# Order of messages and additions in an edge pass, and one-hots by four compares instead of one

## The diff under test

The one-hots of all three passes are made by four compares of 128 columns, each against one column of destinations, instead of one compare of 512. In the equivariant pass a turn has the order message part, two additions, message part, two additions, message part, one-hots, instead of an addition before each part and one behind the last.

```diff
 def one_hot(dve, s, onehot, b, half):
 
-    four = [P, 4, P]
-    return dve.tensor_tensor(onehot[:, 4 * half:4 * half + 4], broadcast(s["iota"][:], four, 1),
-                             broadcast(s["dstS"][:, bass.ds(4 * b, 4)], four, 2), ALU.is_equal)
+    for u in range(4):
+        last = dve.tensor_scalar(onehot[:, 4 * half + u], s["iota"][:], s["dstS"][:, bass.ds(4 * b + u, 1)], None, ALU.is_equal)
+    return last
...
                 tiles = node_tiles(dve, s, q)
-                for u in range(4):
-                    add(q, r, u, tiles[u])
-                    if ahead and u < 3:
-                        message(u, nxt, i + (r + 2) // 4, nr)
+                for part, adds in enumerate(((0, 1), (2, 3), ())):
+                    if ahead:
+                        message(part, nxt, i + (r + 2) // 4, nr)
+                    for u in adds:
+                        add(q, r, u, tiles[u])
                 if ahead:
                     one_hots(nxt, nr)
```

## The computation

```python
f0, f1 = fctp_scalar(x0, x1, node_attr, W_l1_0, W_l1_1, MUL)
g0, g1 = f0[edge_src], f1[edge_src]
outA = wA * g0 * e0
outB = wB * jnp.einsum('euk,ek->eu', g1, e1) / SQRT3
outC = (wC * g0)[..., None] * e1[:, None, :]
outD = wD[..., None] * g1 * e0[..., None]
seg = lambda v: jax.ops.segment_sum(v, edge_dst, num_segments=n)
mA, mB, mC, mD = (seg(outA) * inv, seg(outB) * inv, seg(outC) * inv, seg(outD) * inv)
```

## Baseline

| | before |
|---|---|
| time, median of 3 runs | 8424.71 us (8372.12 to 8460.06) |
| the profiled execution, its time and its span | 8395.44 us, 8393.5 us |
| busy share of TensorE, VectorE, ScalarE, GpSimd | 37%, 47%, 21%, 56% |
| first SAGE pass, 40 to 1370 us: TensorE, VectorE, GpSimd busy | 1089.16, 459.39, 852.66 us |
| second SAGE pass, 1466 to 2866 us: TensorE, VectorE, GpSimd busy | 853.41, 612.89, 897.48 us |
| equivariant pass, 5105 to 6630 us: TensorE, VectorE, ScalarE, GpSimd busy | 878.80, 862.34, 868.72, 837.89 us |
| mean gather of the second SAGE pass | 983 ns |
| granted TensorE clock in the three passes | 0.65, 0.74, 0.68 |

### One profiled run, no edit

How to read it: one execution, slowest core, us unless ns; L and a number is a source line. 1 busy time by engine, 2 the same in 40 slices (tenths; PEclk the granted TensorE clock), 3 DMA queues, 4 the chain that set the end, 5 groups by cost and what they waited for, 6 DMA issues and landing times. The chain is left out here.

```text
span 8393.5 us, 87060 instructions
## 1 busy us (share of the span) xinstructions
PE 3093.1 (37%) x14090; PEld 2266.7 (27%) x14090; DVE 3933.3 (47%) x14072; ACT 1766.8 (21%) x5960; POOL 4713.8 (56%) x4854
## 2 busy tenths in 40 slices
PE   7897775566666510000000014655565710000000
PEld 6777674444444300000000002332333410000000
DVE  3333335545443432554455664555555632343456
ACT  0110002111110101222223234555555300000002
POOL 5666663666666446455544445555555247766664
PEclk6666666777787755555555556676676755555555
DMA  3333335655555222111111114222232132222220
GB/s 94 86 85 87 85 87 134 197 176 161 166 165 167 61 47 46 33 36 39 37 32 34 31 30 118 78 76 75 78 78 76 43 104 57 48 47 48 48 48 24
DMA packets 437708, 663.96 MB, mean 79 GB/s; under 512 B 162356, under 2 KB 273878, under 8 KB 437156
## 3 DMA queue, kind: packets, MB, share of 16 engines
q0 software_dynamic: 186400, 444.29, 20.8%
q10 hardware_dynamic: 127152, 159.92, 6.4%
q1 hardware_dynamic: 123860, 56.46, 2.9%
HBM read 559.60 MB, written 100.68 MB: 79 GB/s over the span
## 5 line engine op out<-in xcount | busy, mean ns | idle before, releaser
L1344 POOL DMA_INDIRECT mb_rows<-x_tab,mb_idx x906 | 856.9, 946 | 897.1 <-ACT mb_ps L1391 627.3
L1747 POOL DMA_INDIRECT eq_frow<-fx_tab,srcS x880 | 850.2, 966 | 677.1 <-DVE eq_msg L1848 454.7
L819 POOL DMA_INDIRECT s_rows<-y_split,srcS x880 | 865.1, 983 | 568.0 <-issue 225.5
L500 POOL DMA_INDIRECT s_rows<-in_x,srcS x880 | 860.7, 978 | 486.8 <-issue 250.6
L1793 PE MATMUL eq_ps<-eq_msg,eq_onehot 128*128 128x320 f32 x1760 | 878.8, 671 | 688.4 <-DVE eq_onehot L204 542.3
L2036 POOL DMA_INDIRECT gt_rows<-h_tab,gt_idx x906 | 879.3, 970 | 421.7 <-issue 284.4
L1769 ACT ACTIVATE eq_pb<-eq_wrow 128x64 f32<-128x64 f32 (+1 forms) x3520 | 872.9, 334 | 682.9 <-DVE eq_msg L1848 374.4
L1793 PEld LDWEIGHTS eq_ps<-eq_msg,eq_onehot 128*128 128x128 f32 x1760 | 500.0, 298 | 1067.1 <-DVE eq_acc L1856 749.6
L1453 PE MATMUL mb_ps<-ident,mb_rows 128*128 128x128 f32 x49 | 12.0, 336 | 1989.9 <-ACT mb_rows L1420 1987.6
L893 PE MATMUL s_ps<-s_onehot,s_rows 128*128 128x128 bf16 x5280 | 533.4, 263 | 469.5 <-issue 238.9
L1000 DVE TENSOR_TENSOR s_agg<-s_agg,s_ps 128x256 f32 x880 | 369.8, 420 | 710.1 <-DMA s_es<-in_side 396.3
(11 more groups left out here) (436 smaller groups left out, 5978.2 us busy)
## 6 DMA issues: line engine op xcount, KB each, us to landing
eq_wrow<-w_tab ACTq DMA_DIRECT2D x223, 264.0 KB
w_tab<-s_wrow ACTq DMA_DIRECT2D x220, 264.0 KB
s_es<-in_side ACTq DMA_DIRECT2D x220, 136.0 KB
mb_rows<-x_tab,mb_idx POOLq DMA_INDIRECT x906
gt_rows<-h_tab,gt_idx POOLq DMA_INDIRECT x906
s_rows<-in_x,srcS POOLq DMA_INDIRECT x880
s_rows<-y_split,srcS POOLq DMA_INDIRECT x880
eq_frow<-fx_tab,srcS POOLq DMA_INDIRECT x880
```

The source lines that it names most:

```text
L500: pool.indirect_dma_start(rows[:, n % SLOTS, :], None, a["x"], bass.IndirectOffsetOnAxis(ap=s["srcS"][:, n:n + 1], axis=0)).then_inc(gathe ...
L819: pool.indirect_dma_start(rows[:, n % SLOTS, :], None, t["ys"], bass.IndirectOffsetOnAxis(ap=s["srcS"][:, n:n + 1], axis=0)).then_inc(gath ...
L1344: pool.indirect_dma_start(rows[:, r, n, :], None, t["x1"], bass.IndirectOffsetOnAxis(ap=idx[:, r, n:n + 1], axis=0)).then_inc(gathered[r][ ...
L1747: pool.indirect_dma_start(frow[:, n % SLOTS, :], None, features, bass.IndirectOffsetOnAxis(ap=s["srcS"][:, n:n + 1], axis=0)).then_inc(gat ...
```

## Forecast, written ahead of the run

The prediction took ScalarE to set the equivariant pass's cycle. It subtracted 15 us for gathers from 8424.7 us, with about 0 for compares and additions, giving about 8410 us, range 8340 to 8490.

## Timing with the edit

The kernel now needs 1.1% more time.

The kernel with the change takes 8507.21 us (median of 10 runs, 8490.34 to 8522.92), the kernel before 8411.73 us (10 runs, 8372.12 to 8460.06). The ratio is 1.0113, with a 95% interval of 1.0092 to 1.0135: slower by about 95 us. The profiled execution's span is 8499.8 us, 106.3 us more than before.

A forecast was written before the change was run, and what follows sets the result against it.

The forecast's parts named there:

- VectorE has idle time in all passes; about 0: All three passes: four compares per quad, 0.5 to 1.07 us together, fit VectorE's idle time and cost about 0.
- The cycle appears to be set by ScalarE: Equivariant pass: ScalarE's scaled weights, 6.62 us end to end, set the cycle, not VectorE, where the change acts.
- The additions move the one-hots by about 0.4 us, which is free: Equivariant pass: PE starts about 0.4 us later, inside VectorE's wait of 2.58 us before the first message; counted as nothing.
- 15 us from shorter gathers: GpSimd's gathers, all passes: 68 us would go were GpSimd the limit; 15 us counted, as GpSimd also waits for others.
- The way to slower: First pass: non-overlapping compares delay additions TensorE awaits, 0.38 us x 220 quads = 84 us, so 8508 us; slower by over 1%: 0.15.

## Looking back

### Why the prediction was wrong

The change made the kernel slower by 1.13% (8507.21 against 8411.73 us). The main cause is the four compares. Alone they cost 2.7% (8654.32 against 8421.11 us); the new order alone cost nothing (8405.58 us). One compare per quad became four, with three more address computations in the passes that run as loops. Part of the loss is shown to come from these instructions themselves and not from the time that they compute; the rest was not separated.

- **"VectorE has idle time in all passes; about 0" for the compares: this is the step that failed.** VectorE's idle time was real, and the compares did overlap (four in 0.87 us, between the forecast 0.5 and 1.07 us). But the sum counted only how long VectorE computes, and took the effect on other engines as nothing:
  - In the first SAGE pass (+48.7 us), VectorE's loop grew from 275 to 323 instructions. At each of the 26 branches back it then waited 2.77 us instead of 0.26 for its instructions, with 134 instruction packets instead of 13. With 48 small instructions put ahead of the loop, run once and changing nothing else than where it stands, the branches took 0.23 us, the packets were 13 again, and the pass's excess fell from 3.7% to 2.5%. In what was left, TensorE was no longer idle than without the compares, but the same products took 1114.6 us instead of 1089.6 and 1074.1 us in two kernels without them, at a granted clock of 0.62 instead of 0.65 and 0.66. This, and the 14.5 us of the second SAGE pass, came with the compares too (with the order alone the two passes took 1311.9 and 1388.5 us, no longer than before). Whether it is their 0.18 us more per quad, their number or their kind (by a scalar, not by a tensor) was not separated.
  - In the equivariant pass (+47.1 us), ScalarE lost time though its program is unchanged: only 81 of its 220 blocks of 16 activations ran without a hole, instead of 201, and its busy and idle time grew by 44.7 us together. Instructions of other engines can do this. Six counts of spare semaphores per quad by SyncE, which nobody waits for, added to the kernel before, made it 151 us slower (1.2 to 2.5%); six by VectorE 62 us (0.4 to 1.0%). That the compares act in the same way fits, but is not shown: alone they cost far more than the counts of VectorE, which are as many instructions. The cause of ScalarE's slow steps stays open.
- **"The cycle appears to be set by ScalarE": right.** Messages started at most 0.53 us (90th percentile) after ScalarE's last activation, before and after. The inference from it was wrong: that work of VectorE inside its own wait is free. From block end to block end ScalarE went from 6.91 to 7.14 us.
- **The additions move the one-hots by about 0.4 us, which is free: the size was off, the verdict held.** From first message to the end of the one-hots it became 4.98 us instead of 3.42, since an addition right behind another one stands still for 0.36 us until that one is complete. VectorE still waited 1.44 us for ScalarE, and the order alone was no slower. Together with the compares the order even helped: 1564.7 us for the pass, against 1704.4 with the compares alone. Why it helps was not tested.
- **15 us from shorter gathers: not seen.** The mean gather of the first SAGE pass fell from 978 to 954 ns, and GpSimd waited 548.6 us instead of 486.8; in the equivariant pass it rose from 966 to 978 ns.
- **The way to slower had the right time, 8508 us, by luck: its mechanism was wrong.** It was to be four compares of 0.268 us that do not overlap. They did overlap, and the time was lost at a branch of VectorE, in TensorE's slower products and in ScalarE's torn blocks.

The Trainium skill, in Runtime: NRT & Kernel Launch, section Instruction fetch mechanics, has a rule for the branch: a taken branch whose target is not in the fetched window forces a fetch of the target before the engine goes on. The trace agrees: 2.77 us, with the first packet about 1 us behind the branch. The same section gives blocks of 256 instructions of which two are held. Here VectorE's packets came every 128 instructions, 8192 bytes each; a loop of 323 that touched four such blocks was fetched anew each time, and the same loop over three was not. The measurement decides.

### What to carry to other kernels

Count a change's instructions, address computations included, and not only its busy time. Where a loop grows, compare the time from its branch back to the next instruction and the packets of the instruction queue; if both jump, a few instructions ahead of the loop can put it right. When the engine that sets the pace is held by its own instruction stream ("issue"), instructions on another engine may slow it, as here those of VectorE and of SyncE did; fewer and wider operations can then be worth more than idle time suggests.

### What the runs showed of the hardware

- VectorE's branch back took 0.23 to 0.26 us where the loop lay in three blocks of 128 instructions, and 2.77 to 2.88 us where it lay in four. In the Möbius layer, a loop of 661 instructions took 2.72 to 2.97 us at each branch back in the kernel before.
- ScalarE's sequencer, whose register instructions mostly take under 0.1 us, made steps of about 0.7 us: 621 us of the 1517.6 us of the equivariant pass already in the kernel before.
- In the first SAGE pass the same 4812 products of TensorE took 1074.1 us at a granted clock of 0.66 and 1114.6 us at 0.62, with about the same idle time (218.2 and 211.3 us).
- A loop of SyncE with six counts of semaphores per quad and no waiter lengthened the kernel by 1.8% (1.2 to 2.5%).
